# Two-layer decoder on eight cores: order and number format at the end of the expert choice, and fillers between the value products of the path attention

**Profile.** One profiled execution on the slowest core, in us unless ns is written; L12 is line 12 of the kernel. 1 busy time (PEld: TensorE's weight loads), 2 busy tenths in 40 slices (PEclk: granted clock), 3 DMA queues, 4 the chain that ended last, 5 costly groups with the idle time before them and its releaser, 6 DMA issues. The chain is left out here.

```text
span 657.4 us, 11089 instructions; the slowest of 8 cores (652.7 to 657.4 us)
## 1 busy us (share of the span) xinstructions
PE 581.5 (88%) x4459; PEld 416.8 (63%) x4459; DVE 402.4 (61%) x706; ACT 333.0 (51%) x563; POOL 197.1 (30%) x164
## 2 busy tenths in 40 slices
PE   6899999848999999998999897798699895988996
PEld 4677777636677666776666573365477682555884
DVE  2655555578677677774278745799869622423455
ACT  3376777735667766665355428000034503555663
POOL 1436776660001000000035324122444002443552
PEclk9799999968999999998999899799989958899999
DMA  8900000002211221110000005000000000200000
GB/s 233 305 0 2 0 1 0 1 14 45 33 35 38 44 49 27 37 20 1 1 1 0 1 0 193 1 1 0 1 2 3 2 2 5 81 1 1 0 1 16
DMA packets 23090, 19.72 MB, mean 30 GB/s; under 512 B 18368, under 2 KB 20160, under 8 KB 22144
## 3 DMA queue, kind: packets, MB, share of 16 engines
q1 hardware_dynamic: 23040, 19.03, 11.2%
HBM read 15.09 MB, written 0.26 MB: 23 GB/s over the span
## 5 line engine op out<-in xcount | busy, mean ns | idle before, releaser
L835 PE MATMUL s_s_ps<-s_Kbd,s_Qbd 128*128 128x512 f32 x216 | 65.0, 440 | 18.7 <-DVE s_E L1035 9.4
L966 ACT ACTIVATE s_E<-s_E 128x1024 f32<-128x1024 f32 x36 | 38.1, 1059 | 73.5 <-DVE s_E L1035 73.5
L1033 DVE TENSOR_REDUCE s_top<-s_s_ps 128x16 f32<-128x1024 f32 x36 | 44.1, 1224 | 39.0 <-PE s_s_ps L835 25.4
L1268 POOL TENSOR_TENSOR s_h<-s_u,s_a 128x512 f32<-128x512 f32 x16 | 20.2, 1283 | 143.5 <-ACT s_u L1237 143.5
L835 PEld LDWEIGHTS s_s_ps<-s_Kbd,s_Qbd 128*128 128x128 f32 x216 | 41.4, 206 | 31.3 <-issue 19.6
L862 PEld LDWEIGHTS s_o_ps<-s_Vbd,s_PT 128*64 128x64 f32 x1152 | 36.5, 138 | 18.1 <-ACT s_PT L996 12.5
L1035 DVE TENSOR_TENSOR s_E<-s_s_ps,s_top 128x1024 f32<-128x1024 f32 x36 | 44.1, 1224 | 1.2
L862 PE MATMUL s_o_ps<-s_Vbd,s_PT 128*64 128x18 f32 x1152 | 40.1, 213 | 3.8 <-ACT s_PT L996 3.8
L2251 ACT ACTIVATE s_share<-s_E 128x128 f32<-128x128 f32 (+7 forms) x8 | 5.5, 686 | 74.5 <-DVE s_E L2379 74.5
L996 ACT COPY s_PT<-s_t_ps 128x512 f32<-128x512 f32 x72 | 38.3, 583 | 8.7 <-PE s_t_ps L849 8.4
L849 PE MATMUL s_t_ps<-ident,s_E 128*128 128x128 f32 x288 | 39.9, 283 | 0.0
(11 more groups left out here) (470 smaller groups left out, 1493.5 us busy)
## 6 DMA issues: line engine op xcount, KB each, us to landing
s_Kbd<-s_K SPq DMA_DIRECT2D x112, 32.0 KB
s_C<-in_ctxT SPq DMA_DIRECT2D x9, 256.0 KB, 2.9
others<-in_xT SPq DMA_DIRECT2D x1, 1792.0 KB, 12.1
s_raw_experts<-in_s_gate SPq DMA_DIRECT2D x1, 1280.0 KB, 8.0
s_raw_experts<-in_s_up SPq DMA_DIRECT2D x1, 1280.0 KB, 10.6
s_raw_experts<-in_s_down SPq DMA_DIRECT2D x1, 1280.0 KB, 6.6
s_w_down<-in_s_down SPq DMA_DIRECT2D x1, 1024.0 KB, 8.9
s_raw_experts<-in_s_gate SPq DMA_DIRECT2D x1, 1024.0 KB, 11.3
```

What stands on the lines that cost most here:

```text
L835: mm = pe.matmul(s_ps[:, b], Qbd[u][:, q, at], Kbd[:, u, k, at], start=(q == 0), stop=(q == k == 1 and not masked))
L966: act.activation(E[:, pr % 2], E[:, pr % 2], ACT.Exp, scale=DH ** -0.5).then_inc(exp_ready, 1)
L1033: dve.tensor_reduce(top[:, e], s, AX_X, ALU.max).then_inc(top_ready, 1)
```

**Timings so far.**

- time, median of 3 runs: 663.78 us (659.65 to 670.86)
- the profiled execution's own time: 659.22 us
- its span on the slowest core (core 6; the eight cores 652.7 to 657.4): 657.4 us
- busy share of PE, PEld, DVE, ACT, POOL: 88%, 63%, 61%, 51%, 30%
- mean granted TensorE clock, core 6: 0.944
- end of the expert choice: last round's sum to the next stage's first load: 370.59 to 394.17 us
- end of the path attention: first value product to the next stage's first load: 525.48 to 548.73 us

**Computes.**

```python
def _L0_ffn_ref(x, Wg, W1, W2, W3):              # B, T, C, H, E = 4, 256, 128, 256, 8
    n = b * t                                    # 4096 tokens
    capacity = max(1, int(CAPACITY_FACTOR * n / e))          # 512
    x_flat = x.reshape(n, c)
    scores = (x_flat @ Wg.T).T                               # (8, n)
    top_vals, token_idx = jax.lax.top_k(scores, capacity)
    token_w = jax.nn.softmax(top_vals, axis=-1)
    xg = x_flat[token_idx]
    h = jax.nn.silu(jnp.einsum('eic,ehc->eih', xg, W1)) * jnp.einsum('eic,ehc->eih', xg, W3)
    y = jnp.einsum('eih,ech->eic', h, W2) * token_w[..., None]
    out = jnp.zeros_like(x_flat).at[token_idx.reshape(-1)].add(y.reshape(-1, c))
    return out.reshape(b, t, c)

# path attention, its end
    p = jax.nn.softmax(logits, axis=-1)
    o = jnp.einsum('bhij,bhjd->bhid', p, vh)
    return jnp.swapaxes(o, 1, 2).reshape(b, t, HR * HD) @ o_w.T

x = _layernorm(x + _L0_ffn_ref(x, ...))
x = _layernorm(x + _L1_attn_ref(x, ...))
```

**Modification.** In the expert choice stage the last expert's down products are issued before the room product instead of after it; the fillers of 256 columns (6 and 3) become fillers of 512 columns (7 and 2) that stand after the room product and after the part product. The weights are written as two float32r parts, high and low, and the shares become two float32r products for each f32 one. The first of the centre products goes between the shares of experts 5 and 6. The table of exp and log is loaded by hand ahead of the exponential, and the load before the log of the norm is left out. In the path attention four fillers follow each of the first three pairs of value products. A float32r copy of the identity is made in the stage before.

```diff
--- before.py
+++ after.py
...
@@ -1295,6 +1295,7 @@
 
         self.w_router, self.same, self.before = sb("w_router", [P, self.NE]), sb("same", [P, P]), sb("before", [P, P])
         self.same_r = ctx.enter_context(nc.sbuf_tensor("s3_same_r", [P, P], F32R))
+        self.ident_r = ctx.enter_context(nc.sbuf_tensor("s3_ident_r", [P, P], F32R))
         self.steps = ctx.enter_context(nc.sbuf_tensor("s3_steps", [P, self.ROUNDS, 3], I32))
 
         self.flat = sb("router", [P, self.SL * P + self.SL])
@@ -1321,9 +1322,10 @@
         pool.wait_ge(self.x_high_ready, 1)
         pool.tensor_tensor(self.x[0][:], g["X"][:], self.x[1][:].bitcast(F32), ALU.subtract).then_inc(self.x_low_ready, 1)
 
-    def place(self, dve):
+    def place(self, dve, ident):
         dve.wait_ge(self.loaded, 64)
         dve.tensor_copy(self.same_r[:], self.same[:]).then_inc(self.rounded, 1)
+        dve.tensor_copy(self.ident_r[:], ident[:]).then_inc(self.rounded, 1)
         dve.wait_ge(self.zeroed, 1)
         dve.tensor_scalar(self.part_columns, self.w_router[:, None, :].to_broadcast([P, self.SL, self.NE]), 1.0, None, ALU.mult).then_inc(self.placed, 1)
 
...
@@ -1383,7 +1385,7 @@
         part = sb("part", [P, 1])
         inv = sb("inv", [P, 1])
         exps = sb("exps", [P, T])
-        weight = sb("weight", [P, T])
+        weight = sb("weight_low", [P, T], F32R), sb("weight_high", [P, T], F32R)
 
         sums_ps, positive_ps, top_ps, room_ps, part_ps = (
             bits_ps[:, 0:4], bits_ps[:, 8:12], bits_ps[:, 16:17], bits_ps[:, 24:25], bits_ps[:, 32:33])
...
@@ -1423,7 +1425,7 @@
             router.score(pe, g, CHUNKS - 1)
             ex.gate_half(pe, 0, 0)
             keep_warm(pe, g, bits_ps[:, W // 2:], 2)
-            pe.wait_ge(router.rounded, 1)
+            pe.wait_ge(router.rounded, 2)
 
             def sum_bits(i):
 
@@ -1451,30 +1453,37 @@
                 sum_bits(2 * k)
             ex.down_whole(pe, NE - 2, 1)
             sum_bits(ROUNDS)
-            pe.wait_ge(ex.silu_ready, 2 * NE)
-            keep_warm(pe, g, ex.gate_ps[:, 1, 0:W // 2], 6)
+            ex.down_whole(pe, NE - 1, 0)
+            ex.down_whole(pe, NE - 1, 1)
             pe.wait_ge(above_counted, 1)
             pe.matmul(room_ps, same[:], tied[:, 0:1], start=True, stop=False)
             pe.wait_ge(equal_counted, 1)
             pe.matmul(room_ps, before[:], tied[:, 1:2], start=False, stop=True).then_inc(p_step, 1)
-            ex.down_whole(pe, NE - 1, 0)
-            ex.down_whole(pe, NE - 1, 1)
+            keep_warm(pe, g, shares_ps[1], 7)
             pe.wait_ge(part_ready, 1)
             pe.matmul(part_ps, same[:], part[:], start=True, stop=True).then_inc(p_step, 1)
 
-            keep_warm(pe, g, ex.gate_ps[:, 1, 0:W // 2], 3)
-            pe.wait_ge(weight_ready, 1)
+            keep_warm(pe, g, shares_ps[1], 2)
+            pe.wait_ge(ex.silu_ready, 2 * NE)
             pe.wait_ge(ex.up_used, 2 * NE)
-            for e in range(NE):
+            pe.wait_ge(weight_high, 1)
+
+            def spread_share(e):
+
                 if e >= 4:
                     pe.wait_ge(weighed, e - 3)
                 for c in range(W // T):
-                    mm = pe.matmul(shares_ps[e % 4][:, c * T:(c + 1) * T], ident[:, e * SL + c:e * SL + c + 1].to_broadcast([P, P]), weight[:],
-                                   start=True, stop=True)
+                    row = ident_r[:, e * SL + c:e * SL + c + 1].to_broadcast([P, P])
+                    pe.matmul(shares_ps[e % 4][:, c * T:(c + 1) * T], row, weight[1][:], start=True, stop=False)
+                    if e == 0:
+                        pe.wait_ge(weight_low, 1)
+                    mm = pe.matmul(shares_ps[e % 4][:, c * T:(c + 1) * T], row, weight[0][:], start=False, stop=True)
                 mm.then_inc(share_ready, 1)
 
-            pe.wait_ge(ex.y_ready, NE - 1)
-            for e in range(0, NE, 2):
+            def centre_sum(e):
+
+                if e == 0:
+                    pe.wait_ge(ex.y_ready, NE - 1)
                 if e < NE - 2:
                     pe.wait_ge(summed, e // 2 + 1)
                 for half, out in enumerate(y_halves):
@@ -1483,6 +1492,14 @@
                     mm = pe.matmul(out, g["centre"][:], ex.y[:, e, half * HW:(half + 1) * HW], start=(e == 0), stop=(e == NE - 2))
                     if e == NE - 2:
                         mm.then_inc(centred_sum, 1)
+
+            for e in range(6):
+                spread_share(e)
+            centre_sum(0)
+            spread_share(6)
+            spread_share(7)
+            for e in range(2, NE, 2):
+                centre_sum(e)
             keep_warm(pe, g, shares_ps[0], 4)
             norm.last_tensor(pe, 0)
             keep_warm(pe, g, shares_ps[0], 10)
@@ -1494,11 +1511,12 @@
                 ex.copy_up(act, k)
                 if k >= 2:
                     ex.copy_y(act, k - 2)
+            load_ln_exp(nc, act)
             act.wait_ge(negtop_ready, 1)
             act.activation(exps[:], s[:], ACT.Exp, bias=negtop[:, 0:1]).then_inc(exp_ready, 1)
             ex.copy_y(act, NE - 2)
             ex.copy_y(act, NE - 1)
-            norm.last_scalar(act, 0)
+            norm.last_scalar(act, 0, load=False)
 
         @block.vector
         def _(dve):
@@ -1585,7 +1603,9 @@
             dve.wait_ge(p_step, 3)
             step(dve.reciprocal(inv[:], part_ps))
             dve.wait_ge(part_ready, 1)
-            dve.tensor_scalar(weight[:], hits[:], inv[:, 0:1], None, ALU.mult).then_inc(weight_ready, 1)
+            dve.tensor_scalar(weight[1][:], hits[:], inv[:, 0:1], None, ALU.mult).then_inc(weight_high, 1)
+            dve.wait_ge(weight_high, 1)
+            dve.scalar_tensor_tensor(weight[0][:], hits[:], inv[:, 0:1], weight[1][:].bitcast(F32), ALU.mult, ALU.subtract).then_inc(weight_low, 1)
             for e in range(NE):
                 dve.wait_ge(share_ready, e + 1)
                 dve.wait_ge(ex.y_ready, e + 1)
@@ -2187,6 +2207,8 @@
                 mm.then_inc(o_ready, 1)
                 if pair:
                     turn_out(pair - 1)
+                if pair < PAIRS - 1:
+                    keep_warm(pe, g, banks[:, PAIRS - 1], 4)
             project_half(0)
             turn_out(PAIRS - 1)
             keep_warm(pe, g, banks[:, 3], 4)
```

More of the change, by code:

```diff
@@ L1075, in _ @@
             if router:
-                router.place(dve)
+                router.place(dve, ident)
             chunks(body)
@@ L1345, in expert_choice_stage @@
     SL, T = router.SL, router.T
-    same, same_r, before, steps = router.same, router.same_r, router.before, router.steps
+    same, same_r, before, steps, ident_r = router.same, router.same_r, router.before, router.steps, router.ident_r
     TOP_BIT, ROUNDS = router.TOP_BIT, router.ROUNDS
@@ L1404, in expert_choice_stage @@
         last_room = sem("room_ready")
-        weight_ready, share_ready, weighed, summed, last_summed, centred_sum = (
-            sem("weight_ready"), sem("share_ready"), sem("weighed"), sem("summed"), sem("last_summed"), sem("centred_sum"))
+        weight_high, weight_low, share_ready, weighed, summed, last_summed, centred_sum = (
+            sem("weight_high"), sem("weight_low"), sem("share_ready"), sem("weighed"), sem("summed"), sem("last_summed"), sem("centred_sum"))
         HW = W // 2
```

**After the run.** New time over old: 0.9944, so faster.

| | before | after |
|---|---|---|
| time, median of 23 runs each | 664.03 us | 659.41 us |
| ratio, 95% interval | | 0.9944 [0.9922, 0.9965] |
| profiled execution, its own time | 659.22 us | 661.12 us |
| its slowest core | 657.4 us | 659.1 us |

The account below looks back on a forecast made before the run. One TensorE-VectorE-TensorE chain, partly at half clock, was taken to set the end of both places. About 4.0 us (expert choice) plus 2.4 to 3 us (path attention) made about 6.7 us, 1.0%; expected 656.5 us, range 650 to 662.

Parts of the forecast that it names:

- 4.0 us at the end of the expert choice: End of the expert choice: earlier part product, faster shares and multiplies, slipped centre product and missing table load sum to about 4.0 us.
- the price of the path attention: Value products: two pairs give back 1.6 us each, projections about 2 us, twelve fillers cost 2.8 us; net 2.4 to 3 us.
- the doubt of the forecast: Value products: the clock falls all the same, twelve fillers at half clock add 5.5 us; holding given three chances in four.
- The reason that the forecast gave for it: Value products: fillers should hold the clock, since the same kind stand between small products of the loop before, at full clock.
- The part product 1.6 us earlier: End of expert choice: with down products ahead of the room product, the part product starts at about 375.25, about 1.6 us earlier.
- The shares as float32r parts: Expert choice: first two experts' shares some 0.6 us less; multiplies at VectorE's own 0.69 us save 1.2 us over seven experts.
- The centre product slipped in: End of expert choice: the first centre product slipped between the shares gives perhaps 0.3 us.
- The table load: End of expert choice: the missing load gives only 0.3 us, as ten fillers (2.32 us) would end the stage in its place.

**Why the prediction was right in direction and wrong in size.**

The prediction expected 656.5 us, 7.3 us or 1.1% less than its base; its own terms add up to 6.7 us, some 4.0 us at the end of the expert choice and 2.4 to 3 us in the value products. Measured was 0.56%, some 3.7 us.

**The main cause.** The fillers between the value products give nothing to the core that sets the time: alone in the kernel before they made it 1.0015 [0.999, 1.004] times as long. They save 3.3 us (23.3 to 20.0 us) on a core whose clock falls in the value products, and cost 2.8 us (17.2 to 20.0 us) on a core where it does not fall there. In the profiles before, after and with either part alone, three or four of the eight cores spent some 27 us of the path attention's loop over blocks, which stands just before, at half clock, so that it took 58.1 instead of 51 to 53 us. In the two kernels without fillers there were seven such cores, and on five of them the value products kept the full clock to their end. Before the change the two kinds came out alike: 58.1 + 17.2 = 75.3 us and 51.8 + 23.3 = 75.1 us. After it they are 58.1 + 20.0 = 78.1 us and 50.8 + 20.0 = 70.8 us.

The time is that of the slowest of eight, and by the spans nearly every execution has a core of the first kind (which core it is was read in the profiles alone): after the change the slowest core was at 655 us or more in 12 of 13 executions, while three quarters of all cores were below 654. So the cores' mean span fell by 6.4 us (655.8 to 649.4), while the slowest fell by 3.0 us (659.8 to 656.8), in executions timed apart. In the changed kernel, too, the fillers hardly move the slowest core: without them its mean span was 657.2 us, with them 656.8 (timed apart as well). That the 6.4 us come near the forecast's 6.7 confirms nothing: in the two profiles the cores gained on average 3.1 us at the end of the expert choice and 1.0 us in the value products, not 4.0 and 2.4 to 3.

**The step that failed** is the price of the path attention, 2.4 to 3 us saved by the fillers; alone they saved nothing (1.0015, about 1 us longer, with an interval from 0.7 us shorter to 2.6 longer). The price was read from the rows of one core of one execution, the slowest by 0.3 us; core 5 of the same profile, at 657.1 us, had run the same products at a clock of 1.00 and had nothing to win. On a core like the one read the price was about right (3.3 us), and that fillers hold the clock there, which was the doubt of the forecast, came true: 1.00 through the value products on all eight cores. The reason that the forecast gave for it, fillers of the same kind at full clock in the loop, was also that of the core read: on core 5 the first four fillers of the loop took 1.89 us at half clock, against 1.04 us at full.

**The part product 1.6 us earlier**, since the last down products move ahead of it into the wait for the thresholds. Right for the core that was read, and only for it in that size. On it the part product (the sum of the softmax parts) began 6.19 us after the last round's sum and now begins at 4.65. On a core whose clock had not fallen it began at 4.65 before as well, waiting for VectorE and not for the down products. Core 7 before (start us, us, idle before):

```profile
371.88 1.96 PE L1203 MATMUL s_y_ps<-s_h,s_w_down 128*128 128x512 f32 x4
...
374.00 0.08 DVE L1584 DVE_READ_ACCUMULATOR s_hits<-s_scores_ps,s_room,s_exps 128x1 f32 x1
374.13 0.38 PE L1463 MATMUL s_bits_ps<-s_part,s_same 128*128 128x1 f32 x2 [0.29 <-DVE s_hits L1584]
```

The down products end at 373.84 and the sums only at 374.08. So of this item the three cores without a fall gained nothing, the other four 0.9 to 1.3 us. After the change the clock stood at 1.00 over the end of the expert choice on all eight cores, where it had been 0.86 on the core read and 0.92 on those four; whether the new order or the longer fillers hold it there was not separated.

**The shares as float32r parts.** The forecast was 1.2 us from VectorE's own pace and 0.6 us at the start. The 0.6 us hold for the core that was read, whose first shares ran partly at half clock: from the first share product to the first multiply 1.73 us there and 1.08 after the change. On core 7, at full clock, the multiplies began 6.85 us after the last round's sum both before and after (the wait for the low part eats what the shorter products give), and ended at 13.58 and 12.54: 1.0 us. One 0.73 us wait of VectorE, for shares that stand behind the first centre product, took back part of it.

**The centre product slipped in**, forecast as 0.3 us, was worth more: from the last multiply to the first residual sum 2.3 us before, 1.3 us after.

**The table load** that falls away, forecast as 0.3 us since the ten fillers end the stage in its place, came out so: from the first residual sum to the next stage's first weight load 5.53 us before and 5.23 us after, though VectorE is through 0.8 us earlier.

Together the end of the expert choice became 2.3 us shorter on the three cores without a fall, 3.3 to 3.5 us on four, and 4.5 us on the one that was read. With this part alone the kernel took 0.9969 [0.9937, 1.0001] times as long as before, some 2 us less in place of 4.0 (by the interval, 4.2 us less to none), the mean slowest core 2.6 us less. This term, too, was the gain of the one core read.

**What stays open.** 0.9969 and 1.0015 for the two parts do not quite add to 0.9944; the intervals allow it, and a core where the clock falls in both places gains from the fillers (21.7 us of value products without them, 20.0 with). How much of the 3.7 us that accounts for was not measured. That the loop at half clock is what sets the slowest core is shown in direction only: with fillers in the loop as well, its second stretch at half clock was gone from the slowest core and the 58.1 us from all cores of the profile, and the slowest core's mean span was 653.6 us (4 executions) instead of 656.8 (13 executions, timed apart). The first stretch at half clock was not removed on most cores by any run, and why the clock comes back sooner on some cores than on others stays open.

**What to carry to other kernels.**

Where the time is that of the slowest core, read the rows of all cores before pricing a stage: a saving found on one core is worth at most the distance to the slowest core that does not have it, here 0.3 us. Fillers that hold a clock are a cost on every core whose clock would have held anyway (2.8 us here); put them where the core that ends last loses its clock, and look first at which stretch that is. When products at the end of a stage are replaced by faster ones, look for the fillers behind them, which may end the stage instead.

**What the runs showed of the hardware.**

The same program loses the clock at different points, and for different times, on different cores of one execution, with the same instructions ahead. Before the change all eight cores fell to half clock as the loop began; cores 1, 5 and 7 spent some 27 us of the loop there, in two stretches, the others 7 to 10 us, and these others fell again in the value products, for some 14 us. The levels seen were 0.50 (1.2 GHz) and 1.00 (2.4 GHz). The Trainium skill, page "TensorE: Matmul & The Clock Gate", section "What's actually happening", states that what watches the engine is free-running and does not start anew with the kernel; loops of 58.1 and 50.8 us side by side are in keeping with that, and no run here tests it.

Not every fall has a pause of TensorE just ahead of it. Ahead of the loop there is one: 3.63 us of waiting for VectorE on every core; with this wait cut to 1.88 us by zero products the clock of the slowest core fell all the same, and for as long. In the loop's second stretch (0.52) and in the value products (0.51) the trace shows TensorE busy in 14.00 of 14.00 us, with small products, and the last pauses that the trace shows had ended long before the clock fell: 18 us before it fell for the second time in the loop, 5 us or more before it fell in the value products.

A float32r product of 256 columns follows the one before it after 0.11 to 0.12 us at full clock, so that four of them, two parts of two products, take less than the 0.86 us that the two f32 products took (1.73 us from the shares of two experts to the next two).
